# Routing of two mixture-of-experts layers: a semaphore for the gate's loads, and another order of TensorE's work

### Which function is being tuned?

```python
def _L0_ffn_ref(hidden_states, router_w, router_b, w1, w2):
    logits = x @ router_w + router_b
    route = jax.nn.softmax(logits, axis=1)
    max_prob, max_ind = jnp.max(route, axis=1, keepdims=True), jnp.argmax(route, axis=1)
    ...
    y = jax.nn.silu(a) * g @ w2[e]
    out = jnp.where((max_ind == e)[:, None], y, out)
    return out * max_prob

def _L1_ffn_ref(x, W1, b1, W2, b2, gate_W, shared_W, shared_b, gamma, beta):
    probs = jax.nn.softmax(flat @ gate_W, axis=-1)
    topk_w, topk_idx = jax.lax.top_k(probs, 2)
    topk_w = topk_w / topk_w.sum(axis=-1, keepdims=True)
    combine = (jax.nn.one_hot(topk_idx, n_exp, dtype=flat.dtype) * topk_w[..., None]).sum(axis=1)
    out = 0.5 * jax.nn.gelu(flat @ shared_W + shared_b, approximate=False)
    for e in range(n_exp):
        h = jax.nn.gelu(flat @ W1[e] + b1[e], approximate=False)
        out = out + combine[:, e:e + 1] * (h @ W2[e] + b2[e])
    ...

x = x + _L0_xattn_ref(_layernorm(x), ctx_1024, ...)          # x: 2048 x 256, context: 1601 x 256
x = x + _L0_ffn_ref(_layernorm(x), ...)                      # 8 experts, the best one
x = x + _L1_xattn_ref(_layernorm(x), ctx_1024, ctx_1024, ...)
x = x + _L1_ffn_ref(_layernorm(x), ...)                      # 8 experts, the best two, one shared
```

### What was edited?

In both routing stages the loads that the first chunk's logits need (the gate, in layer 0 its bias, and the expert indices that the one-hots are compared with) count on a semaphore `gate_in` of their own, and TensorE's first logits and VectorE's first choice wait for it. The other loads stay on `loaded`, which is now waited for ahead of the shared expert's products and of the naming of the tiles. The gate's bias is issued as the second load, where it was the fifth. On TensorE the rank products of chunk 0 stand ahead of the logits of chunk 1.

```diff
--- before.py
+++ after.py
@@ -1619,7 +1619,7 @@
                  ).then_inc(b.w1_in[t % 2], 16)
 
 
-PE_ROUTE = (("T", 0), ("S", 0), ("T", 1), ("S", 1), ("N", 0), ("T", 2), ("N", 1), ("S", 2), ("T", 3), ("N", 2),
+PE_ROUTE = (("T", 0), ("S", 0), ("T", 1), ("N", 0), ("S", 1), ("T", 2), ("N", 1), ("S", 2), ("T", 3), ("N", 2),
             ("S", 3), ("N", 3))
 
 
@@ -1677,11 +1677,11 @@
         "loaded", "turned", "copied", "logit", "chain", "onehots", "carried", "ranked", "numbered", "twin", "placed"))
     shifted, exped, gated, shares, shared_out, totals, named, sent = (b.sem(n + x) for x in (
         "shifted", "exped", "gated", "shares", "shared_out", "totals", "named", "sent"))
-    summed, prepared = b.sem(n + "summed"), b.sem(n + "prepared")
+    summed, prepared, gate_in = b.sem(n + "summed"), b.sem(n + "prepared"), b.sem(n + "gate_in")
     b.initial = b.sem(n + "initial")
     SPARE = b.bank[7][:, E:E + E]
     rows = [xall[:, r * NT:(r + 1) * NT, :] for r in range(top)]
-    LOADS = 16 * (5 if l == 0 else 7)
+    LOADS, GATE_LOADS = 16 * (2 + 3 * l), 16 * (3 - l)
 
     def of_chunk(c):
         return slice(c * TC, (c + 1) * TC)
@@ -1701,12 +1701,13 @@
     with nc.Block() as block:
         @block.sync
         def _(sp):
-            sp.dma_start(gate_w, io[f"gate{l}"].rearrange("(c p) e -> p c e", p=P)).then_inc(loaded, 16)
-            sp.dma_start(iota_e, io["iota"][0:1, 0:E].to_broadcast([P, E])).then_inc(loaded, 16)
+            sp.dma_start(gate_w, io[f"gate{l}"].rearrange("(c p) e -> p c e", p=P)).then_inc(gate_in, 16)
+            if l == 0:
+                sp.dma_start(gate_b, io["gate_bias"].rearrange("(a n) -> a n", a=1)).then_inc(gate_in, 16)
+            sp.dma_start(iota_e, io["iota"][0:1, 0:E].to_broadcast([P, E])).then_inc(gate_in, 16)
             sp.dma_start(iota_rows, io["iota"][1:2, 0:T].to_broadcast([P, T])).then_inc(loaded, 16)
             sp.dma_start(iota_t, io["iota"][0:1, 0:T].to_broadcast([P, T])).then_inc(loaded, 16)
             if l == 0:
-                sp.dma_start(gate_b, io["gate_bias"].rearrange("(a n) -> a n", a=1)).then_inc(loaded, 16)
                 sp.dma_start(b.acc[0][0:S, :].rearrange("(t p) d -> p t d", p=P), b.x[:, :, :]).then_inc(b.initial, 16)
             else:
                 sp.dma_start(shared_w, io["shared_w"].rearrange("(c p) n -> p c n", p=P)).then_inc(loaded, 16)
@@ -1760,7 +1761,7 @@
 
                 pe.wait_ge(copied, DC * (c + 1))
                 if c == 0:
-                    pe.wait_ge(loaded, LOADS)
+                    pe.wait_ge(gate_in, GATE_LOADS)
                 if c >= 2:
                     pe.wait_ge(shifted, c - 1)
                     pe.wait_ge(onehots, c - 1)
@@ -1816,6 +1817,7 @@
             pe.wait_ge(numbered, NCH)
             pe.matmul(SPARE, b.ones[:, :], carry[:, NCH - 1, :], start=True, stop=True).then_inc(totals, 1)
             if l == 1:
+                pe.wait_ge(loaded, LOADS)
                 for c in range(NCH):
                     share(c)
 
@@ -1927,6 +1929,7 @@
             def name():
 
                 dve.wait_ge(totals, 1)
+                dve.wait_ge(loaded, LOADS)
                 link(dve.tensor_tensor(fills[:, :, :],
                                        SPARE.rearrange("p (e a) -> p e a", a=1).to_broadcast([P, E, NT]),
                                        iota_rows[:, 0:NT].rearrange("p (a n) -> p a n", a=1)
@@ -1949,7 +1952,7 @@
 
             norm(0)
             norm(1)
-            dve.wait_ge(loaded, LOADS)
+            dve.wait_ge(gate_in, GATE_LOADS)
             dve.wait_ge(prepared, 3)
             for c in range(NCH):
                 choose(c)
```

### What does the profiler show before the change?

One profiled execution on the slowest core, in us unless ns is written; L12 is line 12 of the kernel. 1 busy time (PEld: TensorE's weight loads), 2 busy tenths in 40 slices (PEclk: granted clock), 3 DMA queues, 4 the chain that ended last, 5 costly groups with the idle time before them and its releaser, 6 DMA issues. The chain is left out here.

```text
span 2188.4 us, 34441 instructions
## 1 busy us (share of the span) xinstructions
PE 2017.6 (92%) x12728; PEld 1041.5 (48%) x12728; DVE 1327.4 (61%) x2176; ACT 1204.3 (55%) x1686; POOL 656.2 (30%) x338
## 2 busy tenths in 40 slices
PE   7899999999999669999689999999999977899993
PEld 4422222322322569999413333333333226899993
DVE  6588888888888522222497887887887625211114
ACT  3499889889889201111316766676776650333331
POOL 2566666666666211111402002001000006312121
PEclk9899999999999679999869999999999996999997
DMA  8512121121210666665540000000100017766663
GB/s 256 202 48 95 47 92 61 47 96 51 78 71 1 200 231 217 217 217 176 130 103 16 21 11 11 22 14 1 30 16 1 1 26 255 207 175 188 176 188 109
DMA packets 112594, 224.65 MB, mean 103 GB/s; under 512 B 15246, under 2 KB 77582, under 8 KB 106414
## 3 DMA queue, kind: packets, MB, share of 16 engines
q1 hardware_dynamic: 95118, 198.94, 27.4%
q0 software_dynamic: 12528, 18.93, 4.5%
q10 hardware_dynamic: 4784, 4.59, 0.7%
HBM read 153.56 MB, written 68.34 MB: 101 GB/s over the span
## 5 line engine op out<-in xcount | busy, mean ns | idle before, releaser
L1564 ACT ACTIVATE arena<-psum 128x512 f32<-128x512 f32 x832 | 434.7, 603 | 238.1 <-PE psum L1356 237.5
L960 DVE TENSOR_SCALAR arena<-psum 128x1024 f32<-128x1024 f32 x416 | 492.7, 1220 | 110.9 <-PE psum L922 110.9
L1388 DVE TENSOR_REDUCE arena<-psum 128x1 f32<-128x802 f32 (+1 forms) x512 | 481.7, 985 | 102.1 <-PE psum L1285 100.0
L836 POOL TENSOR_TENSOR arena<-arena 128x2048 f32<-128x2048 f32 x112 | 402.6, 3600 | 223.1 <-DVE arena L960 223.1
L872 PE MATMUL psum<-arena 128*32 128x512 f32 x3328 | 401.3, 598 | 2.7 <-ACT arena L991 2.5
L991 ACT ACTIVATE arena<-arena 128x2048 f32<-128x2048 f32 x208 | 383.7, 1895 | 0.9 <-POOL arena L836 0.9
L2058 PE MATMUL psum<-arena 128*128 128x128 f32 x2720 | 318.4, 277 | 3.4 <-DVE arena L2147 3.4
L2058 PEld LDWEIGHTS psum<-arena 128*128 128x128 f32 x2720 | 317.6, 194 | 7.5 <-issue 4.6
L1285 PE MATMUL psum<-arena 99*128 99x512 bf16 (+2 forms) x1024 | 272.9, 350 | 17.4 <-DVE arena L1388 15.5
L1356 PE MATMUL psum<-arena 102*128 102x512 bf16 x832 | 268.6, 386 | 4.8 <-ACT arena L1564 3.4
L2105 POOL DMA_INDIRECT acc<-arena x62 | 95.8, 1546 | 449.1 <-DVE arena L2173 248.6
(11 more groups left out here) (210 smaller groups left out, 1209.2 us busy)
## 6 DMA issues: line engine op xcount, KB each, us to landing
arena<-in_w SPq DMA_DIRECT2D x55, 1024.0 KB, 5.1
arena<-in_w SPq DMA_DIRECT2D x23, 2048.0 KB, 8.0
sorted_in<-xnT SPq DMA_DIRECT2D x64, 512.0 KB, 5.0
arena<-q_parts SPq DMA_DIRECT2D x192, 64.0 KB, 2.3
arena<-sorted_in SPq DMA_DIRECT2D x62, 129.0 KB, 2.1
arena<-k_parts SPq DMA_DIRECT2D x18, 416.0 KB, 7.9
k_parts<-arena SPq DMA_DIRECT2D x12, 416.0 KB, 3.4
q_parts<-arena SPq DMA_DIRECT2D x15, 256.0 KB, 4.2
```

What stands on the lines that cost most here:

```text
L836: pool.tensor_tensor(unit(ering, place(c, v, NE)), p, p, ALU.mult).then_inc(squared_pool, 1)
L960: dve.tensor_scalar(unit(pring, place(c, v, NN))[:, 2 * QC * (i % 2):2 * QC * (i % 2 + 1)], pair(i), 1.0, 1.0, ALU.add, ALU.max).then_inc( ...
L1388: dve.tensor_reduce(mx2[:, m // 2, m % 2:m % 2 + 1], slot[k][:, 0:hi - lo], AX.X, ALU.max).then_inc(mread, 1)
L1564: act.activation(ring[:, i % NW, :], b.bank[i % NS1][:, :], ACT.Exp).then_inc(exped, 1)
```

### How fast was the old version?

| | before |
|---|---|
| median of 3 runs | 2190.57 us (2189.94 to 2192.93) |
| profiled execution, its time / its span | 2191.2 us / 2188.4 us |
| granted TensorE clock, mean over the span | 0.944 of full speed |
| PE busy | 2017.6 us (92%) |
| DVE busy | 1327.4 us (61%) |
| ACT busy | 1204.3 us (55%) |
| POOL busy | 656.2 us (30%) |
| first routing stage | 730.0 to 790.6 us |
| first expert stage | from 790.6 us |
| second routing stage | 1795.1 to 1864.4 us |
| second expert stage | from 1864.4 us |

### What was predicted before the run?

The prediction took VectorE's chain, then GpSimd's scatters, to bound the routing stages, and TensorE the expert stages. Savings of 4.5 and 4.8 us sum to 9.3 us, giving 2181.3 us, between 2179.0 and 2186.3.

### What happened to the run time?

Run time stayed within half a per cent, down by 0.44%.

| | before | after |
|---|---|---|
| median of 6 runs each | 2191.15 us (2189.94 to 2193.56) | 2182.55 us (2179.87 to 2183.47) |
| ratio after to before | | 0.9956 (95% interval 0.9944 to 0.9967) |
| profiled execution, its time / its span | 2191.2 / 2188.4 us | 2182.03 / 2179.9 us |
| first routing stage | 60.57 us | 56.33 us |
| second routing stage | 69.32 us | 64.29 us |

A routing stage is counted here from SyncE's first load in it (L1704) to SyncE's first load in the expert stage behind it.

A forecast was written before the change was run, and what follows sets the result against it.

The forecast's parts named there:

- VectorE's idle time: First routing stage: the 4.57 us VectorE waits for rank products; running them ahead of chunk 2's logits saves about 4.5 us.
- a load's wait: Second routing stage: first logits wait for the shared bias; with the gate's own semaphore they start 0.9 us earlier.
- VectorE's chain: Both routing stages: VectorE's rank, normalise, choose sequence sets their end, with GpSimd's scatters behind it; stages save 4.5 and 4.8 us.
- loads and landings behind move along: End of first routing stage: expert's load comes from the same chain, so scatters landing 8.2 us later move with it.
- The way to no gain that the prediction feared most: Scatters and expert's load land as before, DMA engines full; TensorE's first expert steps run longer at low clock; time stays 2190.
- the expert stages are bound by TensorE and keep the gain: Expert stages behind both routing stages: TensorE sets their time, so the 9.3 us saved ahead is kept.

### Why was the prediction right?

**What was measured.** The kernel went from 2191.15 to 2182.55 us, 8.6 us less (ratio 0.9956, 0.9944 to 0.9967); 2181.3 us with a range of 2179.0 to 2186.3 had been forecast, and a saving of 9.3 us. The main cause is the new order on TensorE: the first chunk's rank products no longer stand behind the second chunk's logits. With that order alone, on the old loads, the kernel took 2183.38 us against 2190.78, ratio 0.9956 (0.9940 to 0.9973); with the gate's semaphore alone and the old order 2191.43 us, ratio 0.9998 (0.9989 to 1.0008). Below, a time "into the stage" is counted from the stage's first load; a "choice" is VectorE's first work on a chunk's logits, a "ranking" its read of a chunk's rank products.

**First routing stage: VectorE's idle time.** The prediction said that VectorE idles 4.57 us ahead of its first ranking only because TensorE does logits first that nobody needs yet, and that about 4.5 us come off. The ranking moved from 19.43 to 14.85 us into the stage, 4.58 us earlier. The logits that now run later started 0.4 us later, where 0.6 was forecast, and ended unseen, as said: VectorE's next choice started without idle time. The Trainium skill, PSUM — Partial Sum Buffer, "Engine vs sequencer instructions", says that matmuls start and complete in program order; the trace before agrees, since the products whose inputs were ready at 743.87 us ran at 748.35, behind 3.58 us of logits.

**Second routing stage: the same, and a load's wait.** 3.9 us were forecast for the order and 0.9 us for the wait on the shared bias, 4.8 in sum. The ranking came 4.89 us earlier. Taken apart, the semaphore moved the first choice from 12.35 to 11.45 us (0.90), in the kernel with it alone as in the whole change; the order alone shortened the way from first choice to ranking from 6.92 to 2.93 us (3.99). The stage became 5.03 us shorter: its last scatter was issued 4.82 us earlier (57.77 against 62.59), and the rest is the landing behind it, 2.46 us where it was 2.68.

**What sets each stage's end.** The prediction named VectorE's chain and, in the second stage, GpSimd's scatters, back to back. A kernel with TensorE's old order, in which VectorE filled the idle time by normalising the third chunk ahead of the first ranking, tells the two apart: its second choice came earlier in both stages (20.18 against 25.08 us, 22.06 against 24.86), its first scatter later (21.25 against 21.05, 23.01 against 20.85). The first stage shrank from 60.57 to 55.32 us, the second grew from 69.32 to 71.06. Of this growth 1.25 us came from a load that SyncE issued late in that execution; counted from the first choice, which takes it out, the second choice was still 4.05 us earlier, the first scatter 0.91 us later and the stage's end 0.49 us later. The kernel took 2188.02 us, ratio 0.9986 (0.9976 to 0.9995). So the first stage ends by VectorE's chain and the second by the time of its first scatter. Ranking earlier brings both forward, which is why the changed order pays in both stages.

**Whether the gain is kept.** It was said that loads and landings behind move along. They nearly did: the first stage's ranking gained 4.58 us and its end 4.24. The 0.3 us went between the first expert's load and the loads of the first rows, 8.21 us before and 8.53 after. The kernel with the semaphore alone, with no gain ahead of it, had 8.51 us there, and the one that fills the idle time on VectorE, with the largest gain, 7.81, so this is within the spread of that landing and was not given back because of the shift.

The way to no gain that the prediction feared most began with a weight stream that has the DMA engines full when the expert's load is issued. They were not full: in the 4.2 us ahead of that load they were 17% busy before, and 20% in the 3.7 us ahead of it after.

The Trainium skill, Perfetto Trace Analysis, "DMA Instruction — SWDGE (GPSIMD)", says that the profiler ends the record of a DMA that GpSimd issues when its descriptors are made and not when the data has moved. The trace after the change agrees: the rows' loads, which wait for the landing, start 7.1 us after the last scatter's record ends (776.18 + 0.96 to 784.22). In the second stage the same wait is 2.5 us, and 2.7 before the change. Before the change the DMA engines were 87% busy in that wait in the first stage, where the expert's 2 MB load is issued 0.5 us ahead of the last scatter and lands 8.5 us after its issue, and 14% in the second, where the expert's load is of 1 MB, is issued 11.6 us ahead of it and lands in 6.1 us. So it is likely that the load delays the scatters' landing, as the prediction had it, but no run moved it, and it is not shown.

**The expert stages, where a step missed.** The two routing stages lost 4.24 + 5.03 = 9.27 us, forecast 9.3. The prediction then said that the expert stages are bound by TensorE and keep the gain, and feared as a way to lose it that TensorE's first expert steps run longer at the low clock. A small part of that came, in the first expert stage. TensorE's granted clock was at its lower level, 1.2 GHz (0.50), ahead of the stage, where TensorE stood idle for 15.3 us before and 15.6 us after, and stayed there 5.2 us into the stage before and 6.3 us after, while TensorE was at work (read from stretches of 0.5 us). The columns are the stretch, its length, the busy time of PE, PEld, DVE, ACT and POOL, the granted clock, the DMA share and GB/s, 5.0 to 6.5 us into the stage, before and then after:

```profile
795.57:797.07 1.50, 1.50 (x15) 1.50 (x14) 0.00 (x0) 0.00 (x0) 0.00 (x0) 0.92 0.98 410
...
792.34:793.84 1.50, 1.50 (x10) 1.50 (x9) 0.00 (x0) 0.00 (x0) 0.00 (x0) 0.56 0.99 416
```

The loads of the third tile's rows, which follow TensorE's steps, came 11.32 us into the stage before and 11.82 after: 0.5 us of the first gain was given back there. The other kernels fall in line: with the semaphore alone, which did not shorten the routing, 4.9 us at the low clock and 11.16; with the order alone 6.2 and 11.77; with the idle time filled on VectorE, which shortened it most, 7.0 and 12.18. The second expert stage gave nothing back (269.38 us to the load of its last rows before, 269.39 after).

The whole still comes close to the forecast, in part by luck. Between the two routing stages the kernel took 1004.53 us before and 1004.35 after, so later work in that stretch made up for the 0.5 us in this execution; why was not tried. The span lost 8.5 us, since the stages ahead of the first routing took 1.0 us more (731.01 against 730.00), in code that the change doesn't touch. The kernel with the order alone has the same (731.02), and the two kernels with the old order on TensorE, 729.88 each, do not. With one trace of each kernel it stays open whether this is chance or comes with the new program.

### What carries over to other kernels?

Where an engine takes its work in a fixed order, look at each idle time of the engine that sets the pace and ask what stood ahead of the work that ends it: here 3.6 us of logits, read only 6.6 us after their end (748.49 to 755.08), held up 1.1 us of products that VectorE was waiting for. Filling such an idle time with later work instead is worth the same only where the filled engine's chain sets the end; where a serial consumer behind (here GpSimd's scatters) must start early, the first result has to come earlier. And wait for a load only where it is used: a wait on several loads ends with the last of them, here 0.9 us or more behind the point where the work was ready.

### What did the runs show that was not expected?

The wait for the shared bias is not a constant. In the three kernels that had it the first choice of the second stage came 12.35, 12.59 and 13.60 us into the stage, and 11.45 us in both kernels with the gate's own semaphore; so it cost 0.9, 1.1 and 2.15 us, with the same loads in the same order. The landing varied little: the later of the bias's two loads took 5.6, 5.9 and 5.6 us from issue to landing. The third case is that of a late issue. SyncE took 1.71 us to issue the third load of the stage, where it took 0.42 in the other two, and everything behind it in the queue started 1.3 us later. Why that issue took longer, the trace doesn't show.

And in these traces a routing stage that ended sooner did not hand on all of its gain: in the first expert stage each of the three kernels that shortened the routing ahead of it had TensorE longer at 1.2 GHz, and had lost 0.45 to 0.86 us of a gain of 4.2 to 5.3 us when the third tile's rows were loaded.
